# Sort stage of a graph kernel: 64-wide edge attributes loaded by SyncE into buffers of their own and copied by ScalarE, keys as 16-bit integers

## What was changed

Each chunk's 64-wide attributes are loaded by SyncE into a ring of their own, `wide`, and ScalarE copies them into `stage`; GpSimd's wait for the load goes, since the copy comes ahead of the count that it waits for anyway. The keys are kept in memory and on the chip as 16-bit integers instead of 32-bit floats.

```diff
-        keyT = dram("keyT", (ET, EP))
+        keyT = dram("keyT", (ET, EP), U16)
...
-        keyb = carve(2, CS * EP)
+        keyb = carve(2, CS * EP, dt=U16)
...
-        keyS = carve(len(KEYS), EP)
+        keyS = carve(len(KEYS), EP + 1, dt=U16)
...
+        wide = carve(SR, CS, D)
...
         # SyncE
+            a64_v = a64_in.rearrange("(p t) f -> p t f", p=EP)
...
-                sp.dma_start(keyT[a:b, :], keyS[0:b - a, k, :]).then_inc(key_stored, 16)
+                sp.dma_start(keyT[a:b, :], keyS[0:b - a, k, 0:EP]).then_inc(key_stored, 16)
...
             load_keys(0, 0)
             load_keys(0, 1)
+
+            def load_wide(t, j):
+                sp.dma_start(wide[0:EP, j, :, :], a64_v[:, bass.ds(j * IB + t * CS, CS), :]).then_inc(wide_loaded[j], 16)
+
+            for j in range(JB):
+                load_wide(0, j)
...
             def feed_more(t, j):        # feed, for the first and last trip, in the same way
...
                 load_attr(*chunk(t, j, 3))
+                sp.wait_ge(wide_placed, i)
+                hold(sp)
+                load_wide(*chunk(t, j, 3))
...
         # GpSimd
                 for j in range(JB):
-                    pool.wait_ge(stage_loaded[j], t * 16 + 16)
                     pool.wait_ge(stage_ready, t * JB + (j + 1))
...
         # ScalarE
-                act.copy(keyS[0:b - a, k, :], pC[0:b - a, 0:EP]).then_inc(key_kept, 1)
+                act.copy(keyS[0:b - a, k, 0:EP], pC[0:b - a, 0:EP]).then_inc(key_kept, 1)
...
-            def load_stage(t, j):
-                act.dma_start(stage[0:EP, j, :, 0:D], a64_v[:, bass.ds(j * IB + t * CS, CS), :]).then_inc(stage_loaded[j], 16)
+            def place_wide(t, j):
+                act.wait_ge(wide_loaded[j], t * 16 + 16)
+                hold(act)
+                act.copy(stage[0:EP, j, :, 0:D], wide[0:EP, j, :, :]).then_inc(wide_placed, 1)
...
                 if past(i, JB):
                     act.wait_ge(rows_sent[j], t * (16 * CS))
                     hold(act)
-                load_stage(t, j)
+                place_wide(t, j)
                 keep_edges(t, j, 0)
```

More of the change, by code:

```diff
@@ L347, in graph_kernel @@
         slot_chain = sem("slot_chain")
-        stage_loaded = [sem(f"stage_loaded{r}") for r in range(SR)]
+        wide_loaded = [sem(f"wide_loaded{r}") for r in range(SR)]
         attr_loaded = [sem(f"attr_loaded{r}") for r in range(SR)]
@@ L354, in graph_kernel @@
         attr_kept = sem("attr_kept")
+        wide_placed = sem("wide_placed")
         e_up = sem("e_up")
@@ L932, in stage_ids @@
                 act.copy(stage[0:EP, j, :, IDS:ROW], ids[0:EP, tiles, :]).then_inc(stage_ready, 1)
-            a64_v = a64_in.rearrange("(p t) f -> p t f", p=EP)
-            def load_stage(t, j):
-                act.dma_start(stage[0:EP, j, :, 0:D], a64_v[:, bass.ds(j * IB + t * CS, CS), :]).then_inc(stage_loaded[j], 16)
+            def place_wide(t, j):
+                act.wait_ge(wide_loaded[j], t * 16 + 16)
+                hold(act)
+                act.copy(stage[0:EP, j, :, 0:D], wide[0:EP, j, :, :]).then_inc(wide_placed, 1)
             def keep_attr(t, j):
```

## The computation

```python
for l in range(5):                                   # layer 0, five sub-layers
    h = leaky(x @ W1[l] + b1[l]) @ W2[l] + b2[l]
    e = leaky(edge_attr_32 @ We1[l] + be1[l]) @ We2[l] + be2[l]
    agg = segment_sum(h[src] * e * dot_scale[l], dst, n)
    x = layernorm(x + agg * res_w[l]) * ln_g[l] + ln_b[l]
# layer 1: degree-scaled graph convolution; layer 2: two graph attentions
# layer 3:
msgs = relu(x[src] + edge_attr_64)
x = x + segment_sum(msgs, dst, n)
# each layer is followed by x = layernorm(x_before + x)
```

## Where the time went without the edit

| | us |
|---|---|
| median of three runs | 7217.39 |
| lowest and highest | 7210.43, 7232.62 |
| the profiled execution's own time | 7237.52 |
| its span in the profile | 7235.9 |
| busy: PE, DVE, POOL, ACT | 5529.5, 5239.2, 3176.5, 2923.1 |

### One profiled run, no edit

One profiled execution on the slowest core, in us unless ns is written; L12 is line 12 of the kernel. 1 busy time (PEld: TensorE's weight loads), 2 busy tenths in 40 slices (PEclk: granted clock), 3 DMA queues, 4 the chain that ended last, 5 costly groups with the idle time before them and its releaser, 6 DMA issues. The chain is left out here.

```text
span 7235.9 us, 277379 instructions
## 1 busy us (share of the span) xinstructions
PE 5529.5 (76%) x87510; PEld 4589.8 (63%) x87511; DVE 5239.2 (72%) x14769; ACT 2923.1 (40%) x5054; POOL 3176.5 (44%) x4856
## 2 busy tenths in 40 slices
PE   4888888835555477777777777776989998999777
PEld 3666666624444277677676676776957775777676
DVE  7555555589999788788788787887755554555698
ACT  2444444424444434344343343444643332333343
POOL 1777777767777355355354453551000000000254
PEclk9899999955555599899899898997679998999999
DMA  2776766622222488588587786884531111111497
GB/s 73 197 200 200 198 200 200 196 61 73 72 72 72 167 218 228 151 229 229 151 228 202 182 227 157 225 228 148 191 120 64 64 61 41 65 64 65 115 235 203
DMA packets 1403299, 1098.89 MB, mean 152 GB/s; under 512 B 1012405, under 2 KB 1171820, under 8 KB 1393466
## 3 DMA queue, kind: packets, MB, share of 16 engines
q1 hardware_dynamic: 787494, 772.05, 34.5%
q0 software_dynamic: 224768, 240.90, 13.8%
q10 hardware_dynamic: 390804, 82.65, 6.1%
HBM read 815.28 MB, written 278.78 MB: 151 GB/s over the span
## 5 line engine op out<-in xcount | busy, mean ns | idle before, releaser
L542 POOL DMA_DIRECT2D big<-rows x2592 | 1415.8, 546 | 3298.3 <-issue 2332.0
L1328 PE MATMUL ps<-big 128*128 128x64 bf16 x41472 | 1919.5, 194 | 630.7 <-DVE big L1830 286.4
L1328 PEld LDWEIGHTS ps<-big 128*128 128x128 fp8e4 x41472 | 1687.0, 98 | 709.9 <-issue 697.5
L1340 PE MATMUL ps<-big 128*128 128x64 bf16 x20736 | 1734.7, 194 | 11.4 <-issue 5.9
L811 POOL DMA_INDIRECT rows<-big x800 | 1064.8, 1331 | 431.6 <-issue 366.7
L1340 PEld LDWEIGHTS ps<-big 128*128 128x128 bf16 x20736 | 1070.6, 98 | 21.9 <-issue 13.9
L1045 ACT CAST big<-big 128x512 bf16<-128x512 f32 x720 | 445.3, 619 | 909.9 <-DVE big L1843 909.9
L1619 DVE SCALAR_TENSOR_TENSOR big<-big 128x1000 f32<-128x1000 f32 (+1 forms) x300 | 361.7, 1206 | 571.0 <-ACT big L917 559.3
L1288 PE MATMUL ps<-identb,big 128*128 128x128 bf16 x2304 | 444.5, 296 | 394.8 <-DVE big L1731 310.9
L1051 ACT CAST big<-big 128x512 bf16<-128x512 f32 x864 | 534.0, 618 | 459.3 <-issue 342.3
L1239 PEld LDWEIGHTS ps<-big 128*125 128x125 f32 (+1 forms) x4800 | 631.9, 197 | 90.0 <-issue 47.9
(11 more groups left out here) (264 smaller groups left out, 9480.9 us busy)
## 6 DMA issues: line engine op xcount, KB each, us to landing
big<-ohsD SPq DMA_DIRECT2D x432, 512.0 KB, 3.8
big<-ohdD SPq DMA_DIRECT2D x432, 320.0 KB, 4.3
big<-rows POOLq DMA_DIRECT2D x2592, 32.0 KB, 3.7
big<-rows SPq DMA_DIRECT2D x2592, 32.0 KB, 3.6
big<-maskD SPq DMA_DIRECT2D x50, 1600.0 KB, 6.7
big<-rows ACTq DMA_DIRECT2D x1728, 32.0 KB, 3.6
big<-keyT SPq DMA_DIRECT2D x100, 488.3 KB
maskD<-big SPq DMA_DIRECT2D x25, 1600.0 KB, 6.2
```

The source lines that it names most:

```text
L542: eng.dma_start(edge[:, s.r, j, :], rows[bass.ds(v[s.r * (hi - lo) + j - lo], P), col]).then_inc(landed[s.r], 16)
L1328: last = pe.matmul(pG[g.r][:, j * D:(j + 1) * D], ohsR[:, g.r, at:at + P].bitcast(F8), slices[:, g.r, q, (3 * k + c) * D:(3 * k + c + 1) * D],
L1340: last = pe.matmul(pacc[:, bass.ds(w[j], D)], hot[:, g.r, j * P:(j + 1) * P], parts[:, g.r, c, j * D:(j + 1) * D], start=False, stop=False ...
```

## A guess before measuring

GpSimd's scatters, 1.63 us each, were taken to pace the sort stage, with VectorE's tail setting its end. The tail beginning 62 us earlier gave 7217 - 62 = 7155 us, range 7128 to 7197 us.

## Timing with the edit

New time over old: 0.993, so faster.

The changed kernel takes 7182.16 us, the median of 8 runs (7159.69 to 7202.49), beside 7233.67 us for the kernel before, run with it 8 times (7210.43 to 7257.28). The ratio is 0.993, with a 95% interval of 0.9914 to 0.9947: about 0.7% faster.

A forecast was written before the change was run, and what follows sets the result against it.

The forecast's parts named there:

- GpSimd paces the stage without a break: Sort stage: with ScalarE, SyncE and VectorE ahead at about 10.9 us a chunk, GpSimd issues its last scatter at about 1435 us.
- the term of 65 us for the waits: Sort stage: GpSimd's 31 waits for ScalarE's attribute load, 64.9 us, vanish, moving the last scatter from 1500 to 1435 us.
- The ring sets the last chunk, and the ring's last chunk the tail: Sort stage's end: last chunk enters at about 1387 us, is kept 9 us later; VectorE's tail begins about 1402 us, 62 us earlier.
- 6 us that were added for scatters stretched by VectorE: Sort stage's end: allowance of 6 us for scatters that VectorE stretches, included in the tail's beginning at about 1402 us.
- One copy more per chunk costs ScalarE nothing that counts: Sort stage: ScalarE's added copy takes 0.59 us a chunk; at about 10.9 us a chunk it stays ahead of GpSimd.
- The load has to leave ScalarE: Sort stage: issuing the attribute load stopped ScalarE 24 times, 194.4 us in 1100 us; the change puts it on SyncE.
- The smaller key load takes nothing from this path, since the compare reads as many keys: Sort stage, keys: the smaller key load gives no gain on the path to the stage's end.
- SyncE might stall in ScalarE's stead: Sort stage: SyncE stalls on wide loads, keys come late, waits stay, 100 copies add time: 7276 us; chance of slower 0.04.
- The later stages do not change: After the sort stage: nothing moves, so the kernel gains the stage's 62 us, 7217 to 7155 us.

## Afterwards

### Why the prediction was right, and where it was wrong

The prediction said: with the load moved to SyncE, GpSimd sends its scatters without a break, the sort stage ends 62 us earlier, and the kernel takes 7155 us, between 7128 and 7197 us. Measured were 7182 us, in that range, and 0.7% less than the kernel before. The path through the stage was the one foreseen; one step, on the keys, was wrong without harm, and one term was too large.

**The main cause.** The kernel is faster because ScalarE no longer stands still in the issue of a load, and the sort stage ends 61.3 us earlier for it. Before, ScalarE's load of the 64-wide attributes was cut into 1000 pieces of 256 bytes per chunk (74255 packets for 74 loads between 300 and 1300 us). Beside SyncE's key loads of 488 KB per chunk 36 of its 100 issues took over 1 us, 271 us in all, up to 12.4 us. During such an issue ScalarE computes nothing, the network stands still behind it, and GpSimd runs out of chunks for 65 us. Four runs show it (ratios to the kernel before):

- Halving the key loads alone, the load of the attributes untouched, left one long issue and gave a ratio of 0.990.
- Loading those halved keys twice, which only puts the bytes back, brought 268 us of long issues back and gave 1.003. The stage was nearly as long as before (12 us shorter); the rest of that ratio lies behind it and is unexplained.
- With full keys and the load still on ScalarE, but in lines of 2 KB, no issue took over 0.66 us, and the ratio was 0.989.
- The same with one word of padding in each row, which cuts the lines into pieces again, brought 256 us of long issues back and gave 0.998.

On ScalarE's queue it takes both, pieces and large loads beside them. And it is ScalarE's standing still that holds the stage up, more than the lateness of the data: in the padded run the attributes were asked for three chunks early, and GpSimd still waited 46.8 us, for a copy of ScalarE's. That the pieces found no room in the queue is the reading that fits; the traces show how long an issue took, not what it waited for inside. The DMA engines as a whole were not full: they were busy 70% of the time before, and 70% with the wide ring alone, which had no long waits of GpSimd and moved 209 instead of 198 GB/s (140 to 1340 us).

This bears on two statements in the Trainium skill, "DMA: Bandwidth & Descriptors". Its section "Queues, rings and completion order" says that SyncE's and ScalarE's loads are two rows on the same 16 engines, between which each engine goes in turn, a packet at a time. The runs agree as far as they go: more bytes in SyncE's row made ScalarE's issues long. The order of the turns is not in the traces. The section "Specifications" of the same page of the Trainium skill names 512 bytes as the smallest transfer that runs at line rate. The traces agree for the two sizes that ran: between 300 and 1300 us, with ScalarE loading the own ring, 18.9 MB in pieces of 256 bytes took 9.0% of the engines' time, 19.8 MB in lines of 2 KB took 5.2%.

**Point by point.**

- *GpSimd paces the stage without a break.* Right: no wait for data is left in 800 scatters. But the term of 65 us for the waits was 11 us too large: from the first scatter's start to the last one's it is 53.6 us less (1309.8 for 1363.4 us), 1.64 us a scatter and not 1.63. In each of the 31 places of a wait a gap of issue of some 0.3 us stayed: without the first, these gaps sum to 243.5 us for 235.5 before. The scatters' own time is 2.8 us more (1067.6 for 1064.8 us). So the last one started at 1447 us and not at 1435 us.
- *The ring sets the last chunk, and the ring's last chunk the tail.* Right: the tail began at 1403.6 us, 1402 us was forecast, and the stage ended 61.3 us earlier. That this is so close is partly luck: the last copy entered the ring at 1395.3 us, 8 us later than forecast, and 6 us that were added for scatters stretched by VectorE cover most of it. No run here shows that VectorE stretches them; what made the scatters late is the 11 us above.
- *One copy more per chunk costs ScalarE nothing that counts.* Right: 0.625 us each, while it waits 194 us for slots.
- *The load has to leave ScalarE.* It came out, but for another reason than the move: with ScalarE still loading, in lines of 2 KB into a ring of its own and beside full keys, the ratio was 0.989. What helped was that the load was no longer cut into pieces.
- *The smaller key load takes nothing from this path, since the compare reads as many keys.* Wrong. That is the step that failed. The compare indeed did not change (335 ns with either type), but the load's bytes were one of the two things that made ScalarE stop, and halving them alone gave the whole gain (0.990). In the change as it was made the step cost the forecast nothing, because the wide ring alone, with full keys, has the whole gain as well (0.9925).
- *SyncE might stall in ScalarE's stead*, the way to a slower kernel. It did not: SyncE's longest issue of that load took 2.0 us, and those over 1 us in the loop were 10, with 12.5 us in all. The pieces were gone there, too, so this is not a test of the pieces on SyncE's queue beside full keys.
- *The later stages do not change.* As code they do not, and the profiled pair gained 56.5 us of the 61.3 us. The forecast of 7155 us lies 27 us below the measured 7182 us. Of these, 16 us come from the median it started at, 7217 us of three runs, where eight runs had 7234 us. The other 10 us are the gain, 51.5 us between the medians instead of 62 us; with an interval of about 38 to 62 us the forecast gain stands at its edge. Behind the barrier kernels of the same code differ by up to 44 us in single profiles. What makes that stays open.

### What to carry to other kernels

An engine that computes pays for a DMA issue that takes long: look at the longest issue of a line, not at its median (272 ns here, with 12.4 us at the top). Ask how many pieces a load is cut into on either side: one gap per row in the destination turned 125 lines into 1000 pieces, and a buffer without gaps cured it on the same engine. Where two repairs each reach the next limit, their gains do not add: here that limit is GpSimd's 1.64 us a scatter. What is left to shorten in this stage is that pace, and the 75 us from the tail's beginning to the barrier.

### What the runs showed of the hardware

- An issue of a load from ScalarE took 0.27 us or up to 12.4 us, depending on what another engine's queue carried: 36, 1 and 41 of 100 issues over 1 us with key loads of 488 KB, half of that, and half of it sent twice.
- The same bytes in pieces of 256 bytes took 1.8 times the engines' time per byte that they took in lines of 2 KB (9.0% for 18.9 MB, 5.2% for 19.8 MB).
- With the same 1000 pieces on SyncE's queue, beside halved keys, 31 of SyncE's issues in the loop took over 1 us, 54 us in all, up to 4.6 us; 20 of them, with 39 us, were the key loads that come next behind the pieces. Whether SyncE would stall longer beside full keys was not tried.
